# Packing three ordering flags into one register load ahead of each scatter

**Profile.** The page is one execution under the profiler, slowest core; times in us unless marked ns, Lnnn a source line. Parts: engine busy times, 40 slices in busy tenths (PEclk is TensorE's granted clock), DMA queues, the critical chain, the costliest instruction groups (busy, mean ns, idle before and its releaser), DMA issues.

```text
span 534.6 us, 13846 instructions
## 1 busy us (share of the span) xinstructions
PE 496.8 (93%) x4026; PEld 482.5 (90%) x4026; DVE 406.7 (76%) x1253; ACT 327.2 (61%) x1092; POOL 288.4 (54%) x332
## 2 busy tenths in 40 slices
PE   7779999999999999999999999999999989999940
PEld 7669999999999999999999999999998779999930
DVE  6677778788787878786888888787677888888830
ACT  2576657675665675657566756675567727767730
POOL 2488627553643554364445436553685334677773
PEclk9899999999999999999999999999999999999995
DMA  5552300102003010301210030004398976788753
GB/s 170 196 155 85 99 2 33 31 25 105 31 20 118 21 29 11 118 32 30 78 61 21 20 118 31 10 28 141 118 345 298 408 267 141 132 136 145 114 65 39
DMA packets 40213, 53.85 MB, mean 101 GB/s; under 512 B 4598, under 2 KB 34219, under 8 KB 39147
## 3 DMA queue, kind: packets, MB, share of 16 engines
q1 hardware_dynamic: 31856, 41.48, 23.6%
q0 software_dynamic: 8000, 11.86, 11.9%
q10 hardware_dynamic: 314, 0.01, 0.0%
HBM read 28.15 MB, written 25.21 MB: 100 GB/s over the span
## 4 chain that ended last, share of the span: by engine, by line
PE 60%; DVE 11%; issue 8%; DMA 7%; POOLq 5%; ACT 5%; POOL 3%; SPq 0%; DVEq 0%; ACTq 0%
PE bank L1544 12%; PE bank L1546 11%; PE bank L1545 11%; DMA out_x<-norm_probs,th 5%; PE bank L1625 5%; POOLq L729 4%; PE bank L1637 4%; PE bank L1730 4%; PE bank L1720 4%; PE bank L1641 3%; PE bank L1628 2%; PE bank L1735 2%; PE bank L1559 2%; DVE norm_probs L1012 2%; ACT norm_probs L818 2%
## 5 line engine op out<-in xcount | busy, mean ns | idle before, releaser
L628 POOL TENSOR_TENSOR norm_probs<-norm_probs,rden 128x512 f32<-128x512 f32 x64 | 66.5, 1040 | 101.2 <-DVE rden L1192 100.4
L1544 PE MATMUL bank<-acts,weights 128*128 128x256 f32 x384 | 110.1, 287 | 5.3 <-POOL weights L599 5.3
L1545 PE MATMUL bank<-acts,weights 128*128 128x256 f32 x384 | 108.6, 283 | 0.0
L1546 PE MATMUL bank<-acts,weights 128*128 128x256 f32 x384 | 108.3, 282 | 0.0
L818 ACT ACTIVATE norm_probs<-bank,nmax 128x128 f32<-128x128 f32 x256 | 90.4, 368 | 23.8 <-DVE nmax L1148 23.8
L633 POOL TENSOR_TENSOR acts<-uf,acts 128x256 fp32r<-128x256 f32 x64 | 47.5, 742 | 68.7 <-ACT acts L806 68.7
L1544 PEld LDWEIGHTS bank<-acts,weights 128*128 128x128 f32 x384 | 73.3, 191 | 6.2 <-issue 5.0
L742 POOL DMA_INDIRECT out_x<-norm_probs,th x39 | 60.7, 1557 | 25.6 <-DMA out_x<-norm_probs,th 14.2
L1546 PEld LDWEIGHTS bank<-acts,weights 128*128 128x128 f32 x384 | 73.1, 190 | 0.0
L1545 PEld LDWEIGHTS bank<-acts,weights 128*128 128x128 f32 x384 | 73.0, 190 | 0.0
L806 ACT ACTIVATE acts<-uf 128x256 fp32r<-128x256 f32 x64 | 26.8, 419 | 61.3 <-DVE uf L1217 61.2
(11 more groups left out here) (251 smaller groups left out, 1544.5 us busy)
## 6 DMA issues: line engine op xcount, KB each, us to landing
parked<-stage SPq DMA_DIRECT2D x12, 512.0 KB, 3.5
weights<-parked SPq DMA_DIRECT2D x6, 1024.0 KB
slot_rows<-tf SPq DMA_DIRECT2D x8, 680.0 KB, 6.6
spare<-slot_rows SPq DMA_DIRECT2D x39, 136.0 KB
ct<-in_ctx SPq DMA_DIRECT2D x8, 256.0 KB, 2.7
xs<-in_x SPq DMA_DIRECT2D x8, 256.0 KB, 4.8
stage<-in_L_ffn_up_w SPq DMA_DIRECT2D x8, 256.0 KB, 2.8
stage<-in_L_ffn_down_w SPq DMA_DIRECT2D x8, 256.0 KB, 3.1
```

Of the source, the lines that this page charges most:

```text
L628: pool.tensor_tensor(pr[:, s % 2], pr[:, s % 2], rden[:, s % 2, :].unsqueeze(2).broadcast_to((P, 4, P)), ALU.mult).then_inc(probs_ready, 1)
L1544: pe.matmul(ps, wts[1], mov[0], start=first, stop=False, skip_group_check=True)
L1545: pe.matmul(ps, wts[0], mov[0], start=False, stop=False, skip_group_check=True)
L1546: return pe.matmul(ps, wts[0], mov[1], start=False, stop=last, skip_group_check=True)
```

**Timings so far.**

| | before |
|---|---|
| median of 3 runs | 534.79 us (534.63 to 535.72) |
| the profiled execution's own time | 536.77 us |
| span of the profiled execution | 534.6 us |
| TensorE busy, share of the span | 496.8 us, 93% |
| VectorE, ScalarE, GpSimd busy | 406.7, 327.2, 288.4 us |
| scatters (L742), GpSimd | 39, 60.7 us busy, mean 1557 ns, 25.6 us idle before them |
| of that idle time, waits for an earlier scatter's DMA | 14.2 us |
| mean granted TensorE clock | 0.982 |

**Computes.**

```python
scores = softmax(xf @ gate_w.T)                        # 2048 tokens, 8 experts
topk_w, topk_i = top_k(scores, 2); topk_w /= topk_w.sum() + 1e-20
h  = silu(einsum('nd,edh->neh', xf, up_w) + up_b)
ye = einsum('neh,ehd->ned', h, down_w) + down_b
y  = einsum('ned,ne->nd', ye, comb)                    # comb: topk_w at the two chosen experts, else 0
x  = x + tanh(g_ffn) * (y + shared(x))                 # shared: one more expert that all tokens take
```

**Modification.** The three flags of a tile (one, two and three back) are packed as bits 4, 5 and 6 of one integer; GpSimd loads it once and takes the flags out with shifts and masks. The wait for the scatter four back is unconditional; the wait for the one three back is taken only where the third flag stands. VectorE builds the third flag from one more count of tokens per expert (`hist[2]`) and packs the three. The pads at the ends of the experts' lists get a fourth set of dump rows, so that pads of four tiles in a row do not meet.

```diff
-EARLY_GROUPS, LATE_GROUPS = 3, 5
+EARLY_GROUPS, LATE_GROUPS, LAST_GROUPS = 3, 5, 7
...
             for k in range(NPAD):
-                sp.dma_start(pads[:, k, D:ROW], pad_pairs[k % 3].rearrange("p e k -> p (e k)")).then_inc(pads_stored, 16)
+                src = pad_row[:, D:ROW] if k % 4 == 3 else pad_pairs[k % 4].rearrange("p e k -> p (e k)")
+                sp.dma_start(pads[:, k, D:ROW], src).then_inc(pads_stored, 16)
...
                 if t >= 1:
-                    due_1, due_2 = [pool.value_load(turns[t:t + 1, i:i + 1], min_val=0, max_val=16) for i in range(2)]
+                    due = pool.value_load(turns[t:t + 1, 0:1], min_val=0, max_val=112)
+                    due_1, due_2, due_3 = due & 16, (due >> 1) & 16, (due >> 2) & 16
+                if t >= 4:
+                    pool.wait_ge(y_added[t % 4], 16 * (t // 4) + 16)
                 if t >= 3:
-                    pool.wait_ge(y_added[(t - 3) % 4], 16 * ((t - 3) // 4) + 32)
+                    pool.wait_ge(y_added[(t - 3) % 4], due_3 + (16 * ((t - 3) // 4) + 16))
...
             def turn_margins():

+                dve.wait_ge(ring_ready, NPOS)
+                dve.tensor_scalar(missing[:, 2, :], hist[2], -1.0, 3.0 * P, ALU.mult, ALU.add)
                 link(dve.tensor_scalar(far, ntiles, -float(P), float(P), ALU.mult, ALU.add))
-                link(dve.tensor_tensor(floor, hist_t, far.unsqueeze(1).broadcast_to((P, 2, NE)), ALU.add))
-                dve.tensor_tensor(margin[:, 0:3:2, 0:NE - 1], floor[:, :, 0:NE - 1], late_early[:, :, 1:], ALU.max)
-                dve.scalar_tensor_tensor(margin[:, 1, 0:NE - 1], floor[:, 0, 0:NE - 1], float(P), late[:, 1:], ALU.add, ALU.max)
-                for k, at in enumerate((this_tile, tile_before)):
+                link(dve.tensor_tensor(floor, hist_t, far.unsqueeze(1).broadcast_to((P, 3, NE)), ALU.add))
+
+                dve.tensor_tensor(margin[:, 0:3, 0:NE - 1], floor[:, :, 0:NE - 1], missing[:, :, 1:], ALU.max)
+                dve.scalar_tensor_tensor(margin[:, 3:5, 0:NE - 1], floor[:, 0:2, 0:NE - 1], float(P), missing[:, 0:2, 1:],
+                                         ALU.add, ALU.max)
+                dve.scalar_tensor_tensor(margin[:, 6, 0:NE - 1], floor[:, 0, 0:NE - 1], 2.0 * P, missing[:, 0, 1:],
+                                         ALU.add, ALU.max)
+                for k, at in enumerate((this_tile, tile_before, two_before)):
                     done = dve.tensor_scalar(opens[:, k, 0:NE - 1], ends[:, 0:NE - 1], at, 16.0, ALU.is_equal, ALU.mult)
                 link(done)
...
             def turn_table():

-                dve.scalar_tensor_tensor(due[:, 0:2, 0:NE - 1], margin[:, 0:2, 0:NE - 1], 0.0,
-                                         opens[:, 0:1, 0:NE - 1].broadcast_to((P, 2, NE - 1)), ALU.is_gt, ALU.mult)
-                link(dve.scalar_tensor_tensor(due[:, 2, 0:NE - 1], margin[:, 2, 0:NE - 1], 0.0, opens[:, 1, 0:NE - 1],
-                                              ALU.is_gt, ALU.mult))
+                for rows, at in ((slice(0, 3), slice(0, 3)), (slice(3, 5), slice(0, 2)), (slice(6, 7), slice(0, 1))):
+                    done = dve.scalar_tensor_tensor(due[:, rows, 0:NE - 1], margin[:, rows, 0:NE - 1], 0.0,
+                                                    opens[:, at, 0:NE - 1], ALU.is_gt, ALU.mult)
+                link(done)
                 dve.tensor_reduce(turn_f[:, 0:1], due[:, 0, 0:NE - 1], AX.X, ALU.max)
-                link(dve.tensor_reduce(turn_f[:, 1:2], due[:, 1:3, 0:NE - 1], AX.XY, ALU.max))
-                dve.tensor_copy(turns, turn_f).then_inc(turns_done, 1)
+                dve.tensor_reduce(turn_f[:, 1:2], due[:, 1:4:2, 0:NE - 1], AX.XY, ALU.max)
+                link(dve.tensor_reduce(turn_f[:, 2:3], due[:, 2:7:2, 0:NE - 1], AX.XY, ALU.max))
+                link(dve.scalar_tensor_tensor(turn_f[:, 0:1], turn_f[:, 1:2], 2.0, turn_f[:, 0:1], ALU.mult, ALU.add))
+                link(dve.scalar_tensor_tensor(turn_f[:, 0:1], turn_f[:, 2:3], 4.0, turn_f[:, 0:1], ALU.mult, ALU.add))
+                dve.tensor_copy(turns, turn_f[:, 0:1]).then_inc(turns_done, 1)
```

**Effect.** Change in run time: -1.0%.

| | before | with the change |
|---|---|---|
| median, runs taken together | 535.25 us (4 runs) | 530.09 us (4 runs, 528.95 to 531.16) |
| ratio to before, 95% interval | | 0.9895 (0.9872 to 0.9919) |
| span of the profiled execution | 534.6 us | 529.3 us |
| first and last copy start (ScalarE) | 444.5, 515.0 us | 442.8, 513.8 us |
| first and last scatter start (GpSimd) | 445.97, 525.02 us | 444.29, 519.68 us |

Faster by about 1%. Two later sets of runs of the same kernel gave ratios of 0.9933 (0.9907 to 0.9958; 532.08 against 535.79 us) and 0.9907 (0.9875 to 0.9939; 530.24 against 535.63 us), so the gain is some 3.7 to 5.4 us.

A forecast was written before the change was run, and what follows sets the result against it. The prediction took GpSimd's scatters lagging behind ScalarE's copies to bound the kernel's tail: 534.8 us minus 7.5 gained plus 1.0 given back is 528.3 us, with 525.5 to 533 expected 8 times in 10.

The forecast's parts named there:

- a gain of 7.5 us at the end: Tail of the expert tiles: the last scatter follows its copy by 2 to 3 us instead of 10, saving about 7.5 us.
- GpSimd's lag ends the kernel: End of the expert tiles: GpSimd's last scatter begins 10 us after its data is ready; only landing and program close follow.
- GpSimd's period falls to about 1.6 us: GpSimd's scatter loop: one load fewer brings starts to about 1.6 us apart, under the copies' 1.86, so it follows them.
- the 0.30 us between: Between unwaited scatters on GpSimd: 1.85 us between starts against 1.55 of work, the difference laid to the sequencer's register loads.
- the 0.25 that was counted in every tile: GpSimd's sequencer, per tile: the dropped load saves about 0.5 us; shifts, masks and one more wait cost 0.2 to 0.3.
- the forecast's own case for a slower kernel: Expert tiles: unpacking costs what the load did, period stays 1.85 to 2.0, VectorE delays 1.5 us: 536 us; slower 0.08.
- the lag was expected to shrink to 2 to 3 us: Last scatter: 2 to 3 us behind its copy instead of 10, since late two-back waits cannot all be made up.
- 0.26 us of slack per tile: Expert tiles: GpSimd's period of about 1.6 us against copies 1.86 us apart lets it follow the copies despite occasional stalls.
- The 0.5 to 1.5 us given back by VectorE: Two table steps, partly ahead of the first expert matmul: some ten small VectorE operations of about 0.15 us each.

**Why the prediction was right, and which term was off.**

The forecast was 528.3 us, from 534.8 by a gain of 7.5 us at the end and 1 us given back; 530.09 us was measured (ratio 0.9895, 0.9872 to 0.9919), inside the range of 525.5 to 533. The direction held, and so did the part of the mechanism by which GpSimd's lag ends the kernel. The step by which GpSimd was to catch up did not happen, and the gain was forecast too high.

**What holds.** The main cause is that GpSimd's lag behind the finished tiles sets the end of the kernel, and the change cuts it: the last of 39 scatters started 10.0 us behind the start of its copy before (9.5 us behind the copy's end, when its data is ready), and 5.9, 5.6 and 5.5 us in three profiles after. With two register loads per tile and the wait for the scatter three back put back, on the change's own tables, the kernel took 535.54 us and the lag was 9.7 us, so it is these two parts that make the gain. With one packed load and the three-back wait kept, the time was 532.15 and 532.8 us in two sets, about 3 us less, and the lag 8.3 and 7.2 us. The rest, to 530.1 to 532.1 us, is the three-back wait; in the time that part came out as 0.1 and 2.6 us in two sets, in the lag as 1.3 to 2.8 us. How the gain is shared between the two is not settled.

**The step that failed: "GpSimd's period falls to about 1.6 us".** It stayed at 1.86. The prediction saw a scatter of 1.55 us and a period (from start to start) of 1.85, and put the 0.30 us between down to the sequencer's register loads. With all loads taken out and the flags as constants, the period was still 1.86 with 0.30 us idle before each scatter. The 0.30 comes with the scatter. Before the change this could be read from the routing's scatters, which have no load between them: at the end of the attention stage six of them follow another scatter at once, and each starts 0.30 us after it has ended. Two rows of GpSimd's timeline before:

```profile
428.36 0.96 POOL L620 DMA_INDIRECT slot_rows<-spare,routing  x1 [0.30 <-issue]
429.62 0.96 POOL L620 DMA_INDIRECT slot_rows<-spare,routing  x1 [0.30 <-issue]
```

What the packing does is shorten the sequencer's path, the loads, register operations and waits from one scatter's issue to the next. With two loads, the issue steps ahead of the scatters came 2.03 and 1.85 us apart in the chain of waits of the kernel before (the second load took 0.48 us in one, 0.30 in the other), so the path alone was in turn over and level with what the scatter itself takes:

```profile
504.29 0.52 issue
...
506.32 0.52 issue
...
508.17 0.52 issue
```

In an unstalled tile of the change the path is 1.68 us, in the chain of waits of another of its profiles:

```profile
463.66 0.52 issue
464.18 0.29 POOLq L730
464.50 0.15 POOLq L730
...
465.34 0.52 issue
```

That removes up to (2.03 - 1.86 =) 0.17 us per tile, not the 0.25 that was counted in every tile; 0.17 us in about every second of 38 tiles is an estimate of 3 us, which agrees with the 3 us that the packing measured. Under 1.86 a shorter path brings nothing: without any load the time was 529.8 us. A third load instead, which lengthens the path, gave 554.84 us. So the condition of the forecast's own case for a slower kernel, a period that stays at 1.85 to 2.0, came true, and the time fell all the same, because before the change GpSimd's starts were 2.08 us apart on average, not 1.85, and 1.98 us after it. That 530.09 us lies inside the range is owed to that and to the width of the range, not to the step that was forecast.

**What followed from it: the lag was expected to shrink to 2 to 3 us.** The forecast counted on 0.26 us of slack per tile, a period of 1.6 against copies that come every 1.86 us on average. That average hides two stretches. In the first profile of the change the copies of tiles 8 to 33 come 1.91 us apart, so at a period of 1.86 there are some 0.05 us of slack per tile, and the last five come 1.52 us apart, faster than any scatter can follow. The stalls at flagged tiles, whose flag makes them wait until an earlier scatter has landed, are 1.8 us at tile 6, 1.1 at tile 8, 0.3 at tile 13, 0.5 and 0.8 at tiles 21 and 22, together 4.5 us. The lag was 1.3 us before them and 4.2 us at tile 33, so 1.6 us of the 4.5 had been made up; the last five copies add 1.7 us, which gives the 5.9. That more slack makes up more was shown from the other side: with 0.22 us more TensorE work per tile, the scatters had made up their stalls by 498 us and the last one was 3.5 us behind, in a time of 536.1 us. And with no stall to carry, flags being set only where lists share a token, the lag was 1.4 us up to tile 32 and still 3.6 us at the last (0.3 us of it a short stall at tile 33). So at 1.86 the lag of 2 to 3 us was out of reach even without the stalls, a term that the forecast did not count. With a plain write in place of the add, a scatter takes 0.97 us, the lag is 2.7 us and the time 528.29 us.

**The 0.5 to 1.5 us given back by VectorE** were not seen in the time. With the new tables and the old loop the ratio to before was 1.0012 (0.9991 to 1.0032). Most of the added work ahead of the first tile falls into time in which TensorE waits for the first fetched rows. A cost under 1.7 us (0.32% of 535) isn't excluded by the interval, and the profiles hint at some 0.4 us. From the weight load of the first expert matmul (438.19 us before, 436.25 after) to the second copy (446.38 and 444.87) passed 8.2 us before and 8.6 us after, and 8.7 us with the new tables and the old loop; there is one profile of before to compare with.

**What stays open.** The profile of the change begins its tiles 1.7 us earlier than that of before. The first copy stood anywhere between 442.1 and 446.2 us in profiles of kernels with one load, so this part of the difference between the two spans is not shown to belong to the change. Open too is how the gain divides between the dropped load and the dropped three-back waits: no run drops the waits and keeps two loads.

A version for all inputs that clearly beats the change was not found: a flag proved from two sets of counts, which spares the stall at tile 6, took 531.17 us beside 530.24 us for the change, though its last scatter was only 4.6 us behind. Flags set as constants only where lists share a token took 528.36 us, 1.4 us less than the change's flags as constants within overlapping intervals, but they hold for these inputs alone.

**What to carry to other kernels.**

When an engine's period is longer than its instruction, look for the same instruction elsewhere in the trace with nothing in between before putting the gap down to what stands beside it: the gap may belong to the instruction, and then it bounds what trimming the sequencer can bring. A follower whose period is almost the pace of what it follows keeps most of each stall to the end: here 0.05 us of slack per tile made up 1.6 us of 4.5, and 0.22 us more made up all of it. Take the pace by stretches: a fast last stretch of the leader leaves the follower a lag that no slack before it removes. Register loads add up on a sequencer: here one was hidden behind the scatter's own 1.86 us (no gain from dropping it), and three took the period to 2.59 us.

**What the runs showed of the hardware.**

- An indirect scatter that adds (128 rows of 256 f32) holds GpSimd for 1.55 us, the same scatter without the add for 0.97 us, and a scatter of 272-element rows without an add for 0.96 us. Where scatters of either kind follow one another at once, 0.30 us pass before the next starts, with or without a register load between them: the rows of the routing above have none, and neither had the run without loads, where the adding scatters stood 1.86 us apart.
- A register load on GpSimd's sequencer takes 0.29 to 0.30 us at the median (0.67 us at the longest before, 0.51 after), with another 0.15 us of register operations behind it for its bounds, and small gaps; with three loads per tile the mean period was 2.59 us.
- The span of a GpSimd instruction was not its cost here: 1.55 us in the row, 1.86 us from start to start. The Trainium skill, in Perfetto Trace Analysis, section GPSIMD Engine Instruction, advises to time such instructions by the spacing of their starts and not by their reported duration; these rows agree with it.
- An add lands long after its row has ended. In the chain of waits of the change's third set, the scatter that tile 8 waited for took 4.18 us from start to landing, and one in the kernel before 5.84 us, both with fetches of later tiles still going on; two of the last ones of the change, after the last fetch, took at least 3.66 and 3.72 us. The row of each is 1.55 us long. The Trainium skill, in Perfetto Trace Analysis, section DMA Instruction — SWDGE (GPSIMD), says that the profile's end of such an instruction is the end of writing descriptors and not of moving the data; the waits here agree.
